# The third down tile's load is held until the first chunk of the second h-tile is multiplied

### What is the reference?

```python
xn = layernorm(x)
# attention: q, k, v = split(xn @ Wqkv + bqkv); softmax(q k^T / 16) v
attn = (softmax(q @ k.T * scale) @ v) @ Wo + bo
# feed-forward
xf = xn / 128
inter = silu(xf @ w_gate.T) * (xf @ w_up.T)
inter_q = int8(trunc(clip(inter * 128, -128, 127)))
down = inter_q @ w_down.T
out = int8(trunc(clip(down * 128, -128, 127)))
return x + attn + out
```

### What was edited?

In the SyncE queue's program of h-tile 0, a wait stands between the store of chunk 0 and the load of the down and output-projection weights of h = 2. It holds the queue until TensorE has counted `dn_ready` to B + 1 = 5, which is the end of the first chunk of h-tile 1. The stores of chunks 1 to 3 of h-tile 0 and the load of `x_feat` for h = 2 stand behind it in the same queue. The other tiles are as they were.

```diff
-            def tile(h, par):
+            def tile(h, par, first=False):
 
                 store(h, par, [0])
+                if first:
+                    sp.wait_ge(dn_ready, B + 1)
                 load_down(h + 2)
                 store(h, par, range(1, B))
                 load_x_feat(h + 2, par)
...
-            tile(0, 0)
+            tile(0, 0, first=True)
```

### Where does the old version spend its time?

The page is one execution under the profiler, slowest core; times in us unless marked ns, Lnnn a source line. Parts: engine busy times, 40 slices in busy tenths (PEclk is TensorE's granted clock), DMA queues, the critical chain, the costliest instruction groups (busy, mean ns, idle before and its releaser), DMA issues.

```text
span 1018.3 us, 13510 instructions
## 1 busy us (share of the span) xinstructions
PE 996.1 (98%) x4864; PEld 477.7 (47%) x4864; DVE 630.5 (62%) x1194; ACT 508.6 (50%) x722; POOL 23.2 (2%) x68
## 2 busy tenths in 40 slices
PE   6999999999999999999999999999999989999997
PEld 5556474644444444444444444444444434444443
DVE  7873835665555556555555555555656677888865
ACT  4542535565455544444555545454444655555541
POOL 0000000000000000000000000000000000000000
PEclk9999999999999999999999999999999989999999
DMA  7120201011111001111111111100113234444421
GB/s 279 40 83 1 82 0 42 4 41 43 43 42 41 20 22 41 41 41 41 41 41 41 41 41 41 41 10 32 41 42 117 91 95 145 145 145 144 144 94 42
DMA packets 14731, 64.25 MB, mean 63 GB/s; under 512 B 1889, under 2 KB 3169, under 8 KB 9569
## 3 DMA queue, kind: packets, MB, share of 16 engines
q1 hardware_dynamic: 14688, 63.65, 17.8%
HBM read 55.25 MB, written 8.39 MB: 62 GB/s over the span
## 4 chain that ended last, share of the span: by engine, by line
PE 95%; DVE 2%; ACT 1%; issue 1%; DMA 0%; SPq 0%; ACTq 0%
PE ps L491 29%; PE ps L496 29%; PE ps L572 16%; PE ps L547 4%; PE ps L368 2%; PE ps L416 2%; PE ps L372 2%; PE ps L370 2%; PE ps L395 2%; PE ps L381 1%; PE ps L383 1%; PE ps L385 1%; PE ps L338 1%; PE ps L349 1%; PE ps L358 1%; PE ps L353 1%
## 5 line engine op out<-in xcount | busy, mean ns | idle before, releaser
L491 PE MATMUL ps<-xn,gu_hi 128*128 128x512 f16 x1376 | 521.5, 379 | 1.2 <-issue 1.2
L496 PE MATMUL ps<-xn,gu_hi 128*128 128x512 f16 x1376 | 521.5, 379 | 0.0
L491 PEld LDWEIGHTS ps<-xn,gu_hi 128*128 128x128 f16 x1376 | 134.6, 98 | 164.6 <-issue 2.6
L496 PEld LDWEIGHTS ps<-xn,gu_hi 128*128 128x128 f16 x1376 | 134.6, 98 | 161.8
L572 PE MATMUL ps<-act_q,xn 128*128 128x512 f16 x704 | 163.0, 384 | 4.3 <-issue 4.3
L865 DVE SCALAR_TENSOR_TENSOR sig<-ps,descale,sig 128x512 f32<-128x512 f32 x84 | 62.9, 749 | 144.8 <-ACT sig L1170 144.8
L1170 ACT ACTIVATE sig<-ps,descale 128x512 f32<-128x512 f32 x84 | 56.8, 677 | 152.3 <-PE ps L496 152.3
L572 PEld LDWEIGHTS ps<-act_q,xn 128*128 128x128 f16 x704 | 68.9, 98 | 99.5 <-issue 22.9
L1139 ACT ACTIVATE mag<-sig 128x512 f32<-128x512 f32 (+1 forms) x88 | 55.4, 629 | 91.0 <-DVE sig L865 87.6
L848 DVE TENSOR_SCALAR rnd<-mag 128x512 f32<-128x512 f32 (+1 forms) x120 | 51.1, 425 | 72.9 <-ACT mag L1139 72.6
L855 DVE SCALAR_TENSOR_TENSOR sgn<-tmp,sgn 128x512 f16<-128x512 f32 (+1 forms) x120 | 83.0, 692 | 4.1
(11 more groups left out here) (122 smaller groups left out, 922.7 us busy)
## 6 DMA issues: line engine op xcount, KB each, us to landing
gu_in<-w_gu SPq DMA_DIRECT2D x21, 1024.0 KB, 4.7
xn<-w_down SPq DMA_DIRECT2D x7, 1408.0 KB, 6.5
act_q<-x_tok SPq DMA_DIRECT2D x16, 512.0 KB, 5.7
xn<-x_feat SPq DMA_DIRECT2D x8, 1024.0 KB, 5.6
out<-gu_hi SPq DMA_DIRECT2D x16, 256.0 KB, 2.4
out<-gu_lo SPq DMA_DIRECT2D x16, 256.0 KB, 2.1
act_q<-w_qkv SPq DMA_DIRECT2D x3, 1024.0 KB, 10.9
gu_in<-w_down SPq DMA_DIRECT2D x1, 1024.0 KB, 4.9
```

Source lines behind the costliest of these rows:

```text
L491: nc.tensor.matmul(dst, gu_hi[:, par, g, k, :], xn[:, c, 0, k, :], start=(k == 0), stop=False)
L496: mm = nc.tensor.matmul(dst, gu_hi[:, par, g, k, :], xn[:, c, 1, k, :], start=False, stop=(k == KT - 1))
```

### How long did it take before?

| | |
|---|---|
| time, median of 3 runs | 1019.55 us (1019.29 to 1020.22) |
| profiled execution: its time, its span | 1020.43 us, 1018.3 us |
| TensorE matmul busy | 996.1 us (98%) |
| VectorE busy | 630.5 us (62%) |
| ScalarE busy | 508.6 us (50%) |
| TensorE on the chain that ended last | 95% |
| mean granted TensorE clock | 0.996 |
| HBM traffic | 62 GB/s over the span |
| loads of `dn_in` | 7 of 1408 KB, median 6.5 us from issue to landing |

### What was expected?

It took TensorE to bound the stage. 5.6 us of standing for h = 2 plus 2.9 of slow clock, less 5.8 gained at the loop's entry, gave +2.7 us; it predicted 1022.5 us, 8 in 10 between 1018.5 and 1029.5.

### What happened to the run time?

The edit hardly moved the run time (+0.33%).

Over 20 runs of each, on chips that both kernels used, the changed kernel took 1024.37 us (1021.89 to 1026.97), the kernel before 1020.61 us (1018.67 to 1022.59). The ratio is 1.0033, with a 95% interval of 1.0025 to 1.0041: slower by 3.4 us (2.6 to 4.2).

What follows compares the result with a forecast made beforehand.

Steps and rivals of the forecast that it cites:

- The hole as a fetch of code behind the load: TensorE idle at its loop's entry, about 830.0 to 833.86 us: taken for the loop's code queued behind the down load.
- What of the hole would stay: At TensorE's loop entry, 0.9 us of the idle time was estimated to stay, so 2.9 us go.
- The slow clock's 2.9 us: First 22 down products behind the loop entry, at clock 0.50: 7.72 us instead of 4.85, 2.9 us to be gained.
- The path of the late load: h = 2 load issued about 837.4, maximum 7.6 us later, GpSimd's reduction about 16 later, parts ready near 861.5 us.
- The stall: TensorE wants the parts of h = 2 at 855.9 us, they come near 861.5: it stands about 5.6 us.
- That later tiles would cost nothing: Behind h = 2, later tiles' parts catch up and make no engine stand.
- The clock behind the stall: TensorE's wait for the parts of h = 2 is long enough for the same clock fall: 2.9 us more.
- The sum: 5.6 us of standing plus 2.9 of slow clock less 5.8 gained: +2.7 us; chance of slower 0.77.
- the hole might stay, with 11 us lost: If the loop-entry idle time isn't the load's doing, the chain runs from 842.98 us and costs about 11: 1030.5 us.
- the kernel might be 2.7 us faster: 6.8 us gained at the loop entry, h = 2 wait costing 4.1 at full clock: 1016.9 us; chance of faster 0.15.

### Why was the prediction right?

The last stage goes through eight tiles of output features, h = 0 to 7, and the change holds the weight load of h = 2 until the first of the four chunks of h = 1 is multiplied. The prediction forecast 1022.5 us, 2.95 us more than the 1019.55 it started from, within 1018.5 to 1029.5; the kernel measured slower by a ratio of 1.0033, 3.4 us, at 1024.37 us.

**The main cause.** The load of the down weights of h = 2 is issued 6.5 us into h = 1, at 839.24 us, and the low parts made of it are summed up at 862.08 us, while TensorE stood before the last product of h = 1, where it must wait for them, at 857.8. It waited 4.74 us there and another 0.98 at the entry of h = 2, and ran the next 22 products in 6.6 to 7.3 us over three traces instead of 4.85, partly at half clock. This outweighs what the change gained, about 6 us at the entry of h = 1. When the same load was released one chunk sooner, at the end of h-tile 0, the kernel took 1016.27 us, 0.9953 of the time before; and when it stayed held as in the change but was cut to 64 columns, so that it landed 5 us sooner after its release, the wait was gone and the kernel took 1017.11 us, a ratio of 0.9967.

**The hole as a fetch of code behind the load** was an inference from 3.99 idle us that nothing the profile shows had ended, beside a DMA share of 0.71. It held as far as runs can show: the load makes the hole. With the load cut to 64 columns and held by nothing, the hole was 0.71 us and the clock full, and the kernel took 1015.1 us, a ratio of 0.9951. With a wait at the same place that holds nothing, the hole was 4.10 us again and the kernel took 1019.86 us (0.999). In eight traces TensorE's first product of h = 1 follows its 16 KB instruction packet by 2.6 to 2.9 us, whether the packet comes 2.1 us ahead of the end of h-tile 0 (no large load under way) or 1.3 to 1.5 us behind it (load under way). That the packet is this engine's code is inferred from this; the trace names no engine for it. Why the load delays it by 3.5 us stays open.

**What of the hole would stay** was put at 0.9 us and is 0.5 to 0.6, a guess that came near: the gain there was 3.4 us where 2.9 had been reckoned. The slow clock's 2.9 us came back nearly in full, 7.72 to 5.02 us. Together 6.1 us came back where 5.8 had been reckoned.

**The path of the late load** was right in its parts, within 1 us: 7.6 us from issue to maximum (7.25 measured), 16 us from there to GpSimd's reduction once ScalarE need not wait for TensorE (15.6 in the changed kernel and in both others with a hold), the parts at 861.5 us counted from an entry at 830.9 (they came at 862.5, from 832.78, so 1 us sooner than reckoned). The stall was put at 5.6 us; h-tile 1 took 864.08 - 832.78 = 31.3 us instead of 25.0, so 6.3: the wait of 4.74 us was shorter, but the last product and the entry of h = 2, behind a slowed clock, added 1.6. That later tiles would cost nothing held too: behind h = 2 no product waits for weight parts.

**The clock behind the stall** was reckoned at 2.9 us. The three traces of the changed kernel show 1.7, 2.3 and 2.5: an idle time of 5 to 6 us drops the clock as one of 4 us does, but the length of the slow stretch varies.

**The sum**, +2.7 us, has 1.9 to 2.6 us against it from the end of h-tile 0 on, and 3.4 (2.6 to 4.2) in the times. Its nearness to the traces is in part luck: the first trace has 0.3 us more gained, 0.7 us more of standing and 1.2 us less of slow clock than reckoned. About 1 us of the time's 3.4 is in none of the traces. The opening stage makes spans differ by more than that: of eight traces, the three with the clock at 1.00 from 22 to 24 us end h-tile 0 at 829.3 to 830.1 us, the five with 0.50 at 831.4 to 832.2. It can't be all: the traced run of the kernel before had the good opening and took 1020.43 us, and others took down to 1018.67. Its own slow stretch may be shorter in those, but none of them was traced.

**The two ways out that were named.** That the hole might stay, with 11 us lost, needed it to be the loop's own; it wasn't. Its price was also reckoned unlike the rest: with the 16 us used for the main path, a chain from 842.98 us is ready near 867.5 against a need at 861.7, about 5.8 us and 2.9 of slow clock, 8.7 in all; the 11 come out only if ScalarE's wait for TensorE is left in. That the kernel might be 2.7 us faster, with 6.8 us gained and a stall of 4.1 at a full clock, did not come either: the stall was 6.3 us and the clock fell. A real gain needed about 7 us of earlier release: the kernel with the hold at the end of h-tile 0 gained 4.8 us by the ratio of the times, 5.8 by the trace.

### What carries over to other kernels?

A hole in the bottleneck engine that nothing in the profile ends, at a branch or the entry of a loop, may be its code arriving late behind a large load: look for the instruction packet in the DMA queues, and try the load just behind it, which here gave a ratio of 0.9953. But a load that is moved drags its whole preparation with it. Before holding it, add up landing, scaling and splitting against the moment at which the bottleneck needs the last part: here 7.25 us to the maximum and 15.6 us to the last sum fitted into the 25 us of products of h = 1 when the load went out at its start, and no longer when it went out 6.5 us later.

### What did the runs show of the hardware?

- An instruction packet of 16 KB came about 3.5 us later when a load of 1408 KB was on the DMA engines (1.3 to 1.5 us behind the end of the running code in place of 2.1 us ahead of it), at a DMA share of about 0.9. Without that load the entry of the loop still cost 0.5 to 0.85 us, and 2.6 to 2.9 us lay between packet and first product in all eight traces.
- The same kernel, with holes of 4.6 to 4.7 us in three traces, ran its next 22 products in 6.55, 7.19 and 7.31 us. One trace alone can put the price of a fall of the clock wrong by 0.8 us.
- The opening stage isn't repeatable to a microsecond: from 22 to 24 us the granted clock was 1.00 in the trace of the kernel before and 0.50 in that of the changed one, with the same program up to there on TensorE, and over eight traces the end of h-tile 0 came about 2 us later with 0.50 than with 1.00. Two spans are best compared from a mark behind such a stage.
